# A four-layer language-model tower: the gates of two expert mixtures spread over partitions by DMA instead of by matmul

## What was changed

1. **Gates through DRAM.** A scratch tensor `gates_out` in DRAM is added. When ScalarE has copied a unit's turned gates (`fm2`), SyncE writes the gate rows there (`save_gates`, two DMAs), and for each step reads one gate row (2 KB) back onto all 128 partitions (`spread_gates`; in the third mixture two rows, each onto 64 partitions), into one of 4 slots a unit: the two halves of `big_a`, `fm` and `xT`. A slot is loaded again once the product four steps back is done. `replicate`, `gTb`'s copy in these mixtures, the three-way split and the selecting matrices `sel0` and `sel2` go.
2. **First mixture: relu and gate in one VectorE operation.** `max(z, -b1) * gate`, read from `b0` and written to `hid`; ScalarE has no part in a step. As `relu(z + b) = max(z, -b) + b`, the missing `b * gate` is put into the bias matmul: `b2` becomes `b2 + b1 @ w2` in a new piece of setup (two f32 matmuls of 512 columns into `ps[2]`, two products of 512 columns in `big_a[3]`, one reduction over 1024 numbers and four small operations on VectorE). Unit 2's first transposes and unit 3's first decay product wait for it.
3. **Third mixture.** ScalarE's gelu stays; the next `up` waits for it (`hid_made`) and no longer for the product.
4. **Order.** All `TURNS` are written anew, with one for SyncE. The setup items of VectorE and the units' first items are now mixed; GpSimd's `shift` comes later and waits until the unit's last gate rows have landed.

```diff
+SLOTS = 4
 TURNS = {
+    "SP": (
+        "st000001111100000000101010101010101010101012102222031012012033331202102101203313232121123313232121123332"
...
     "DVE": (
-        "stssstttttttttttttttttttttttttttttttt0100110123022132330023000110011100120000000000000012300000100000123"
-        "11110111212101211101211113022132201231212103212220322222103322133033232323123230232312033333333133303321"
-        "02301201320130123012301230123012301230123012301230123012301230123012301230123000120310020013201023102000"
...
+        "s000sss01t011t1ttt200122t0200ttt0113t03131001200000001000000103t11000111111010101111131t11111t1ttttttttt"
+        "tt202t0t202202ttt02tt303202ttt30313031021232012222301302222130313330132320132303332210212323201333331030"
+        "10120120120210210120331023021021012033103020302102010012030133203120122310032032001311210003210321311321"
...
+        slots = [[big_a[u][:, 0, :], big_a[u][:, 1, :], fm[u][:, :], xT[u][:, :]] for u in units]
...
+        gates_out = nc.dram_tensor("gates_out", [UNITS, 2, LANES, E0, W], F32)
...
+                    def save_gates(step, use, E):
+                        yield
+                        sp.wait_ge(act_step[u], step)
+                        for l in lanes:
+                            sp.dma_start(gates_out[u, use, l, 0:E, :], fm2[u][D * l:D * l + E, :]).then_inc(gates_saved[u], 16)
+
+                    def spread_gates(first, i, use, row, per):
+                        yield
+                        if i == 0:
+                            sp.wait_ge(gates_saved[u], 16 * LANES * (use + 1))
+                        if i >= SLOTS:
+                            sp.wait_ge(hid_gated[u], first + i - SLOTS)
+                        n = P // per
+                        for k in range(per):
+                            sp.dma_start(slots[u][i % SLOTS][n * k:n * (k + 1), :],
+                                         gates_out[u, use, i % LANES, row + k:row + k + 1, :].broadcast_to([n, W])
+                                         ).then_inc(gate_in[u][i % SLOTS], 16)
+
+                    yield from save_gates(AC_G0, 0, E0)
+                    for i in range(LANES * E0):
+                        yield from spread_gates(HG_M0, i, 0, i // LANES, 1)
+                    yield from save_gates(AC_G2, 1, E2)
+                    for i in range(LANES * MT):
+                        yield from spread_gates(HG_M2, i, 1, 2 * (i // LANES), 2)
...
                         pool.wait_ge(pe_step[u], free)
+                        if beta == "be0":
+                            for slot in range(SLOTS):
+                                pool.wait_ge(gate_in[u][slot], gate_landed(HG_M0, LANES * E0 - SLOTS + slot))
...
                         act.wait_ge(pe_step[u], step)
-                        act.activation(gTb[u], b1, ACT.Copy).then_inc(act_step[u], 1)
-                        yield
                         act.activation(fm2[u][:, :], b1, ACT.Copy).then_inc(act_step[u], 1)
...
-                    for i in range(LANES * E0):
-                        e = i // LANES
-                        yield from hidden(i, e, Z_M0, DN_M0, cb("b1_0")[:, e:e + 1], ACT.Relu)
...
                         yield
                         if i:
-                            pe.wait_ge(hid_gated[u], R_M0 + i - 1)
+                            pe.wait_ge(hid_gated[u], HG_M0 + i - 1)
                         up("w1_0", e, l).then_inc(z_made[u], 1)
                         if i == 0:
                             yield from gates
-                        yield
-                        pe.wait_ge(hid_made[u], Z_M0 + i)
-                        replicate("sel0", l, e)
                         if i >= LANES and l == 0:
                             yield
                             down("w2_0", e - 1, False)
...
-                            pe.wait_ge(hid_gated[u], R_M2 + i - 1)
+                            pe.wait_ge(hid_made[u], HM_M2 + i - 1)
                         up("w1_2", m, l).then_inc(z_made[u], 1)
-                        yield
-                        pe.wait_ge(hid_made[u], Z_M2 + i)
-                        replicate("sel2", l, m)
                         if i >= LANES and l == 0:
                             yield
+                            pe.wait_ge(hid_gated[u], HG_M2 + i - 1)
                             down("w2_2", m - 1, False)
...
-                        yield from gating_step(lambda: V.tensor_tensor(parts[0], w1, w2, ALU.add), *zeroed)
-                        yield from gating_step(lambda: V.tensor_copy(short, parts[0]))
-                        yield from gating_step(lambda: V.tensor_tensor(parts[1], parts[0], short, ALU.subtract))
-                        yield from gating_step(lambda: V.tensor_copy(short, parts[1]))
-                        yield from gating_step(lambda: V.tensor_tensor(parts[2], parts[1], short, ALU.subtract))
+                        yield from gating_step(lambda: V.tensor_tensor(g3[u][:, :, 0:E], w1, w2, ALU.add), *zeroed)
...
+                    def gated0(i):
...
+                        dve.wait_ge(z_made[u], Z_M0 + i)
+                        dve.wait_ge(gate_in[u][i % SLOTS], gate_landed(HG_M0, i))
+                        if e >= RING:
+                            dve.wait_ge(down_done[u], DN_M0 + e - RING)
+                        V.scalar_tensor_tensor(hid[u][:, l, e % RING, :], b0, floor0[:, e:e + 1], slots[u][i % SLOTS],
+                                               ALU.max, ALU.mult).then_inc(hid_gated[u], 1)
+
+                    def gated2(i):
...
+                        dve.wait_ge(hid_made[u], HM_M2 + i)
+                        dve.wait_ge(gate_in[u][i % SLOTS], gate_landed(HG_M2, i))
+                        to = hid[u][:, l, m % RING, :]
+                        V.tensor_tensor(to, slots[u][i % SLOTS], to, ALU.mult).then_inc(hid_gated[u], 1)
```

More of the change, by code:

```diff
@@ L27 @@
 KV2 = LANES * (D + H2)
-SPLIT = 3
 ROWS = 32
@@ L317, in tower @@
         stored = signal("stored")
+        gates_saved = signal("gates_saved")
+        gate_in = [[sem(f"gate_in_{u}_{s}") for s in range(SLOTS)] for u in units]
         (LN_A0, LN_M0, LN_IN0, LN_A1, LN_M1, LN_A2, LN_IN2, LN_OUT2, LN_M2, LN_A3, LN_M3) = range(11)
@@ L385, in _, with setup @@
-                sp.dma_start(w3_raw, ballots).then_inc(w3_in, 16)
-                for u in units:
+                def setup():
+                    yield
+                    sp.dma_start(ids_sb[:, :], ids).then_inc(ids_in, 16)
+                    sp.dma_start(ka[:, :], wa).then_inc(a_in, 16)
+                    for i in range(2):
+                        cut = slice(HALF_RAW * i, HALF_RAW * (i + 1))
+                        for part in (slice(0, D), slice(D, P)):
+                            sp.dma_start(up_raw[i][part, :], wup[:, cut]).then_inc(up_in, 16)
+                    sp.dma_start(kb[:, :], wb).then_inc(b_in, 16)
+                    sp.dma_start(bin_raw, binary).then_inc(bin_in, 16)
+                    sp.dma_start(w3_raw, ballots).then_inc(w3_in, 16)
@@ L387, in _ @@
                     sp.wait_ge(h_new[u], H_OUT)
                     sp.dma_start(out[u].rearrange("j p d -> p j d"), h[u][:, :, :]).then_inc(stored[u], 16)
+                in_order("SP", setup(), later(), [program(u) for u in units])
                 for u in units:
@@ L698, in later @@
                     yield
+                    pe.wait_ge(b_in, 16)
+                    a = CB["w2_0"][0]
+                    for i in range(2):
+                        last = pe.matmul(ps[2][:, i, :], cb("b1_0t"), kb[:, a + W * i:a + W * (i + 1)], start=True, stop=True)
+                    last.then_inc(fold_made, 1)
+                    yield
                     pe.wait_ge(a_in, 16)
@@ L764, in turn_back @@
                         last.then_inc(pe_step[u], 1)
-                    def replicate(name, l, m):
-                        pe.matmul(b0, chosen(name, l, m), gTb[u],
-                                  start=True, stop=True).then_inc(rep_made[u], 1)
                     yield from turn_norm(LN_A0)
@@ L1063, in exponential @@
                         then(V.tensor_tensor(dst, p, ex_i[:, 0:n].bitcast(F32), ALU.mult))
+                    yield
+                    dve.wait_ge(b_in, 16)
+                    V.tensor_scalar(floor0[:, :], cb("b1_0"), -1.0, None, ALU.mult)
+                    dve.wait_ge(fold_made, 1)
+                    own = cb("own0")
+                    for i in range(2):
+                        V.tensor_tensor(fold[:, i, :, :], ps[2][:, i, :].rearrange("p (e d) -> p e d", d=D),
+                                        own[:, 8 * i:8 * (i + 1)][:, :, None].broadcast_to([P, 8, D]),
+                                        ALU.mult).then_inc(fold_step, 1)
+                    dve.wait_ge(fold_step, 2)
+                    V.tensor_reduce(fold_sum[:, :], fold.rearrange("p i e d -> p d (i e)"), X, ALU.add).then_inc(fold_step, 1)
+                    dve.wait_ge(fold_step, 3)
+                    a = CB["b2_0"][0]
```

(5 more changed lines are left out.)

159 lines of the change are left out of this document (78 added, 81 removed).

## What the kernel has to compute

```python
# first mixture: 16 experts, hidden 128, top 2 of the gate logits
gate_logits = x @ gate_w + gate_b
topk_vals, topk_idx = jax.lax.top_k(gate_logits, K)          # K = 2
topk_w = jax.nn.softmax(topk_vals, axis=-1)
h = jax.nn.relu(jnp.einsum('bsh,ehf->bsef', x, w1) + b1)
expert_out = jnp.einsum('bsef,efh->bseh', h, w2) + b2
sel = jnp.take_along_axis(expert_out, topk_idx[:, :, :, None], axis=2)
moe = jnp.sum(topk_w[..., None] * sel, axis=2)
# third mixture: 8 experts, hidden 64, top 2 of softmax(logits), weights normalised
for e in range(E):
    h = jax.nn.gelu(tokens @ w1[e] + b1[e], approximate=False)
    y = h @ w2[e] + b2[e]
    out = out + combine[:, e:e + 1] * y
```

## The kernel as it stood

| what | value |
|---|---|
| median of 3 runs | 737.31 us (733.14 to 738.37) |
| profiled execution, its own time | 734.02 us |
| its span, first to last instruction | 732.2 us |
| mean granted TensorE clock | 0.93 |
| TensorE matmul busy | 605.3 us (83%) |
| VectorE busy | 484.2 us (66%) |
| ScalarE busy | 389.5 us (53%) |
| GpSimd busy | 180.7 us (25%) |
| DMA | 7.46 MB in the span, nearly all of it in the first 23 us |

### Its profile

How to read it: one execution, slowest core, us unless ns; L and a number is a source line. 1 busy time by engine, 2 the same in 40 slices (tenths; PEclk the granted TensorE clock), 3 DMA queues, 4 the chain that set the end, 5 groups by cost and what they waited for, 6 DMA issues and landing times.

```text
span 732.2 us, 8720 instructions
## 1 busy us (share of the span) xinstructions
PE 605.3 (83%) x3130; PEld 321.9 (44%) x3130; DVE 484.2 (66%) x947; ACT 389.5 (53%) x667; POOL 180.7 (25%) x146
## 2 busy tenths in 40 slices
PE   0009788999999998898999758678988899999995
PEld 0007643443444353456745444235444554444542
DVE  0796877655454769876686998779789953333321
ACT  0234424544455545442466535454454469999984
POOL 6763011100000304341043347323224420000000
PEclk9999668999999999997899987778999989999998
DMA  9300000000000000000000000000000000000001
GB/s 211 98 13 1 1 1 0 1 0 1 1 0 1 0 2 1 2 1 2 1 0 1 1 0 0 1 0 1 0 1 1 1 0 1 1 0 1 16 14 29
DMA packets 6842, 7.46 MB, mean 10 GB/s; under 512 B 5136, under 2 KB 5392, under 8 KB 6800
## 3 DMA queue, kind: packets, MB, share of 16 engines
q1 hardware_dynamic: 5200, 4.42, 2.3%
q10 hardware_dynamic: 576, 1.45, 0.9%
q0 software_dynamic: 1024, 1.05, 0.7%
HBM read 5.87 MB, written 1.05 MB: 9 GB/s over the span
## 4 chain that ended last, share of the span: by engine, by line
PE 61%; DVE 23%; ACT 8%; issue 5%; DMA 2%; POOL 1%; SPq 0%; DVEq 0%; ACTq 0%
PE ps L735 11%; PE ps L1006 9%; PE ps L984 7%; PE ps L728 6%; PE ps L729 4%; PE ps L767 4%; ACT hid L584 3%; PE ps L858 3%; DVE hid L1239 3%; DMA hid<-wup 2%; PE ps L723 2%; DVE total L1139 2%; DVE xn L1142 2%; PE ps L995 2%; DVE xs L1176 2%
## 5 line engine op out<-in xcount | busy, mean ns | idle before, releaser
L1239 DVE TENSOR_TENSOR hid<-ps,hid 128x512 f32<-128x512 f32 x160 | 105.2, 686 | 73.4 <-PE ps L767 72.9
L683 ACT ACTIVATE hid<-ps 128x512 bf16<-128x512 f32 x256 | 134.4, 618 | 30.4 <-PE ps L1006 28.2
L584 ACT ACTIVATE hid<-ps,kb 128x512 f32<-128x512 f32 x128 | 82.4, 685 | 95.5 <-PE ps L729 95.4
L1006 PE MATMUL ps<-xs,w3z 128*128 128x512 f32 x256 | 118.9, 536 | 5.5 <-ACT hid L683 3.7
L430 POOL TENSOR_TENSOR inv_std<-var,neg_half 128x8 f32<-128x8 f32 x44 | 75.6, 1720 | 174.5 <-DVE var L1148 174.2
L728 PE MATMUL ps<-xs,up_hi 128*128 128x512 f32 x192 | 98.5, 513 | 14.3 <-DVE hid L1239 12.2
L984 PE MATMUL ps<-hid,kbin 128*128 128x512 bf16 x256 | 100.2, 394 | 0.2 <-ACT hid L683 0.2
L1430 DVE TENSOR_TENSOR xs<-ps,big_a 128x512 fp32r<-128x512 f32 x64 | 43.8, 689 | 70.3 <-PE ps L995 70.2
L729 PE MATMUL ps<-xs,up_lo 128*128 128x512 f32 x192 | 79.3, 413 | 0.0
L584 ACT ACTIVATE hid<-ps,kd 128x512 f32<-128x512 f32 x64 | 43.6, 686 | 58.1 <-PE ps L729 30.9
L767 PE MATMUL ps<-xT,kbin 128*128 128x512 bf16 x160 | 58.9, 401 | 15.5 <-ACT hid L584 15.4
(11 more groups left out here) (249 smaller groups left out, 984.8 us busy)
## 6 DMA issues: line engine op xcount, KB each, us to landing
hid<-wup SPq DMA_DIRECT2D x4, 391.0 KB, 13.3
out<-h SPq DMA_DIRECT2D x4, 256.0 KB, 2.3
kd<-wd ACTq DMA_DIRECT2D x1, 911.0 KB, 12.9
kb<-wb SPq DMA_DIRECT2D x1, 885.0 KB, 16.8
sq<-emb_w,ids_sb POOLq DMA_INDIRECT x32, 3.0
ka<-wa SPq DMA_DIRECT2D x1, 320.0 KB, 3.5
krow<-wrow ACTq DMA_DIRECT2D x1, 312.0 KB, 5.6
hid<-ballots SPq DMA_DIRECT2D x1, 256.0 KB, 17.1
```

What stands on the lines that cost most here:

```text
L584: act.activation(hid[u][:, i % LANES, m % RING, :], b0, func, bias=bias).then_inc(hid_made[u], 1)
L683: act.activation(sg[u][:, n % SUMS, :], b0, ACT.Sign).then_inc(s_made[u], 1)
L1006: pe.matmul(b0, w3z[:, j, 2 * b:2 * (b + 1), :].rearrange("p i o -> p (i o)"), xs[u][:, l, :], start=True, stop=True).then_inc(w_made[u], 1)
L1239: V.tensor_tensor(to, b0, to, ALU.mult).then_inc(hid_gated[u], 1)
```

## A guess before measuring

TensorE was taken as the bound in the first mixture, VectorE's fixed order ahead of it. Savings of 39.5 us there and 8 in the third mixture, 47.5 off 734.0, gave 686.5, or 690 in the median's terms; range 664 to 746.

## Measured

The kernel now needs 5.0% less time.

The changed kernel takes 699.74 us (median of 4 runs, 695.33 to 703.61) beside 736.64 for the kernel before (4 runs by now): a ratio of 0.950, 95% interval 0.943 to 0.958. In a later session, with 6 runs, it took 695.85, ratio 0.949 (0.946 to 0.951). The forecast was 690 us in a range of 664 to 746, so the direction was right and the gain too large by 6 to 10 us.

A forecast was written before the change was run, and what follows sets the result against it.

The forecast's parts named there:

- A step of the first mixture: First mixture: without replicate and about half the stalls, a round of 8 steps falls from 10.38 to 8.15 us.
- The new order: Start and first mixture: first product at 86 us instead of 92.3, last at 265, 39.5 us earlier.
- ScalarE: First mixture: ScalarE loses 82.4 us of relu, which gains nobody anything since it wasn't the bound.
- The price of a load: Gate-row DMA in the mixtures: 1.3 us a load, range 0.73 to 2.10, hidden behind TensorE; decides from 1.5 on.
- The alarm: Setup load of `krow`, one row read onto 128 partitions: 141 GB/s, 1.86 us a step, so such reading costs about double.
- VectorE's product: First mixture: the three-operand product costs 0 to 0.04 us more, 0 to 5 us over 128, hidden where TensorE bounds.
- The third mixture and what follows: Third mixture: shorter chain and 32 fewer replicates give 11 us, less 3 for trips: 8 us, bounds 4 and 16.
- A: First mixture: loads at 1.5 to 1.86 us pace it, short of the old time; 690 to 733 us; chance 0.20.
- B: First mixture: loads from 1.90 us on make the kernel slower than before, 762 us at 2.10; chance 0.17.
- C: Gates' trips through DRAM, both mixtures: exposed, 46 us eat the gain; 736 us, no change; chance 0.07.
- D: First mixture: replicate goes but the order's stalls stay and the first product comes no earlier; 707 us; chance 0.06.

The follow-up runs named there:

- r1: The changed kernel as it is, measured again in a later session beside the version with the earlier first product: 695.85 us, ratio 0.949.
- r2: Changed kernel with 15 VectorE setup items moved forward and unit 2's decay product put behind unit 0's first product; later session: 696.05 us, ratio 0.950.
- b1: Changed kernel with the first mixture's relu back on ScalarE and VectorE's product reading both operands from SBUF: 712.63 us, ratio 0.971.
- the loading kernel: Separate kernel that computes nothing and only loads 256 KB pieces (own rows, one same row, distinct rows; queued or alone): 0.68, 1.68, 0.67 us a load queued deep.
- a1: Changed kernel with each load reading 128 distinct rows of an input instead of one gate row 128 times: 700.16 us, ratio 0.952.
- a2: Changed kernel with each first-mixture load followed by a second DMA of the same row to an unread DRAM scratch: 818.19 us, ratio 1.115.
- e1: Changed kernel with a second store of each unit's gates, which the unit's first load must also wait for: 703.60 us, ratio 0.960.

## Looking back

### Why the prediction was right, and by how much it wasn't

*A step of the first mixture: right.* The forecast was 8.15 us for a round of 8 steps, 1.02 a step. The chain shows a stretch of three units, between two equal places 6 steps apart:

```profile
155.96 1.87 PE ps L771 x8
...
159.42 1.01 PE ps L771 x4
...
162.04 1.87 PE ps L771 x8
```

6.08 us for 6 steps, 1.01 each, with no other engine in the chain; the earlier trace rows had 1.30.

*The new order: the term that failed.* "I take 86 us for the first product" came out at 92.8. I had counted VectorE's items and found a sum of zero, and still took 6 us for unit work that fills the first 20 us. It did fill them, but the gates were turned at 79.7 and their first row had landed near 86, and VectorE then had setup left to do until 92.2; the chain is VectorE's alone from 80.0 to 93.6. And "TensorE's work between 92.3 and 304.5 us is 198.3 us of 212.2", less 36 to 38 us, took the work in the stretch as fixed: I had seen that the mixture no longer waits for all gates, and not drawn the consequence that other attention work then falls inside it (84 matmuls, 10.2 us, of which 3.7 came from behind the last product), nor that units 2 and 3 reach their first product 15 and 26 us later than before (151.8 and 167.9 for 136.6 and 141.9), so that from 219 us on two units are left and TensorE and VectorE take turns. Unit 2's first product also waited for its trip. The idle time fell by 4.9 us, where I had counted 6 to 8 of stalls. Of the 17 us by which the trace's gain is short of 47.5, 6.8 are the first product and 8.6 this. What the first seven would have been worth was overrated as well: in r1 and r2 a first product 4 us earlier left the medians equal, within some 3 us.

*ScalarE: half right.* That it "gains nobody anything" holds for its busy time. Taking it out of the step was worth 13 to 17 us, by b1, where VectorE waits 38.9 us for it.

*The price of a load: hidden, as forecast.* I took 1.3 us within 0.73 to 2.10; in the mixture it is 0.84, what I had written down as the deep queue's and then set aside. With 120 loads behind 85 us the last would land at 186 by itself; TensorE paces. A row landed 3.9 us after its issue in the median, where I had about 3. The alarm came from one row, `krow` alone on its queue; the loading kernel shows such a price, 1.68 us, for the same row again and again, and more (3.2) for loads one at a time, and neither is how the mixture loads. The sentence "So reading one row 16 times at once costs about double" is not borne out: 0.68 us against 0.67 for distinct rows. The Trainium skill's row on large pitches (DMA: Bandwidth & Descriptors, Latency and other measured facts) starts at 512 KiB; by an estimate from the 103 GB/s that it gives for 4 and 8 MiB, a load would have taken 2.5 us, to which I gave 3 in 100 here. At pitches of 32 and 128 KB this trace shows nothing of it, with 0.84 us a load.

*VectorE's product: 743 ns* where I had 686 to 728, so +0.06 us, 7 us in all; it was hidden in the middle. In the tail, where VectorE is busy 28.4 of 31 us from 219 to 250 us, it hardly can be; no run tried it.

*The third mixture and what follows: right in sum.* 6.3 us between its products (10.4 in the traces of 97.6 us), 6.4 over all that follows the first mixture, where 8 were taken, in bounds of 4 and 16. Fewer matmuls, but at a lower clock (0.76 for 0.87) and with five products held up by GpSimd.

*Rivals.* A and B (loads pace): no, by the 1.9 us of waiting and by a1; a2 shows what they would have looked like. C (trips exposed): no in its full size, but two of the eight lie on the chain, one in each mixture, and e1's lengthening of all eight cost 7.8 us. I had left the first mixture's to the other units to cover ("the other units do"); unit 2's, 3.99 and 4.25 us where I had 2.3 and 3.5, was not covered. D (only half the gain, 707 us): nearer than I thought. Its two statements, that the first product comes no earlier and that stalls stay, are about what happened; the forecast of 690 and D's 707 lie on either side of the 696 to 700 measured.

### What to carry to other kernels

A row of DRAM spread over partitions by DMA can stand in for a matmul that replicates it, if loads are queued several deep and each reads another row; price it from a deep queue, not from a lone load, and look in the chain for the trip out and back of the unit that arrives late. When work is taken out of a stage that interleaves several units, ask which of their other work, earlier and later, will now lie inside the stage: the stage's work isn't fixed, and its end is set by the unit that arrives last. Judge an edit worth under 1% only beside its rival in one session; here 7 us between two sessions were nothing.

### What the runs showed that was not expected

- The same row read by load after load: 156 GB/s with the DMA engines busy 0.39 of the time, against 388 for a row of its own each time.
- The third mixture in two lengths, 97.6 and 101.4 to 102.9 us, with the same instructions, by the granted clock (0.82, or 0.73 to 0.77).
- TensorE at a granted clock of 0.50 through the whole of 48 to 92.3 us, with 29.18 us of matmuls in it (0.58 and 27.27 us in the later session's trace); before, 31.27 us of them ran at 0.86.
- VectorE products with both operands in SBUF at 1.63 us beside GpSimd's, 0.69 alone; with one operand in PSUM always 0.69.
